# Batch normalization without the copy, with the mask on the last tile alone, on 49 tiles in place of 56, and with the shift in a buffer of its own

## The diff under test

The first copy to `tn` is dropped and the sums are taken from `hn` itself. The mask multiplies only tile 48 (128 x 16), in place, before the first sum and after the subtraction. The sums and the four passes over `hn` (subtract, square, multiply, add) take 49 tiles in place of 56. Beta is loaded into a new buffer `beta` of 64 bytes per partition, ahead of gamma's load, and its use waits for that load alone.

```diff
         part = sb("part", [128, D])
         mean = sb("mean", [128, D])
 
-        def column_mean_vector():
-            V.wait_ge(*vd.now())
-            V.tensor_tensor(tn[:, :, :], tn[:, :, :], bc(valid[:, :], D, 2), ALU.mult).then_inc(*vd.up())
-            V.wait_ge(*vd.now())
-            V.tensor_reduce(part[:, :], tn[:, :, :].rearrange("p j f -> p f j"), X, ALU.add).then_inc(*part_up.up())
+        beta_b = sb("beta", [128, D])
+        beta_up = again(row_sums)
+
+        def beta_sync(w):
+            SP.dma_start(beta_b[:, :], w.rearrange("(a n) -> a n", a=1).to_broadcast([128, D])).then_inc(*beta_up.up(16))
+
+        def mask_last_vector(x):
+
+            V.tensor_tensor(x[:, JT - 1, :], x[:, JT - 1, :], valid[:, JT - 1:JT].to_broadcast([128, D]), ALU.mult).then_inc(*vd.up())
+            V.wait_ge(*vd.now())
+
+        def column_mean_vector(x):
+            V.tensor_reduce(part[:, :], x[:, 0:JT, :].rearrange("p j f -> p f j"), X, ALU.add).then_inc(*part_up.up())
             V.wait_ge(*mean_up.next())
...
         def batchnorm_vector():
-            V.tensor_copy(tn[:, :, :], hn[:, :, :]).then_inc(*vd.up())
-            column_mean_vector()
-            V.tensor_tensor(hn[:, :, :], hn[:, :, :], bc(mean[:, :], NJ, 1), ALU.subtract).then_inc(*vd.up())
-            V.wait_ge(*vd.now())
-            V.tensor_tensor(tn[:, :, :], hn[:, :, :], hn[:, :, :], ALU.mult).then_inc(*vd.up())
-            column_mean_vector()
+            x = hn[:, 0:JT, :]
+            mask_last_vector(hn)
+            column_mean_vector(hn)
+            V.tensor_tensor(x, x, bc(mean[:, :], JT, 1), ALU.subtract).then_inc(*vd.up())
+            V.wait_ge(*vd.now())
+            mask_last_vector(hn)
+            V.tensor_tensor(tn[:, 0:JT, :], x, x, ALU.mult).then_inc(*vd.up())
+            V.wait_ge(*vd.now())
+            column_mean_vector(tn)
...
-            V.tensor_tensor(hn[:, :, :], hn[:, :, :], bc(mean[:, :], NJ, 1), ALU.mult).then_inc(*vd.up())
-            V.wait_ge(*vd.now())
-            V.wait_ge(*row_up.next(16))
-            V.tensor_tensor(hn[:, :, :], hn[:, :, :], bc(row_b[:, :], NJ, 1), ALU.add).then_inc(*vd.up())
-            V.wait_ge(*vd.now())
-            V.nop().then_inc(*row_used.up())
+            V.tensor_tensor(x, x, bc(mean[:, :], JT, 1), ALU.mult).then_inc(*vd.up())
+            V.wait_ge(*vd.now())
+            V.wait_ge(*beta_up.next(16))
+            V.tensor_tensor(x, x, bc(beta_b[:, :], JT, 1), ALU.add).then_inc(*vd.up())
...
             if n < 2:
+                beta_sync(io["L3_gnn_bn_beta"][n, :])
                 row_sync(io["L3_gnn_bn_gamma"][n, :])
                 batchnorm_vector()
                 batchnorm_tensor()
                 batchnorm_scalar()
-                row_sync(io["L3_gnn_bn_beta"][n, :])
             relu_vector()
```

## What the kernel has to compute

```python
def _batchnorm(x, gamma, beta):
    mean = jnp.mean(x, axis=0)
    var = jnp.mean(jnp.square(x - mean), axis=0)
    return (x - mean) * jax.lax.rsqrt(var + BN_EPS) * gamma + beta
...
    h = _nnconv(h, src, dst, edge_attr, edge_w[i], edge_b[i], root_w[i], root_b[i])
    h = _batchnorm(h, bn_gamma[i], bn_beta[i])
    h = jax.nn.relu(h)
```

## The kernel as it stood

| what | us |
|---|---|
| time, median of 3 runs | 10775.51 (10771.48 to 10777.37) |
| the profiled execution's own time | 10777.9 |
| its span | 10776.6 |
| VectorE busy in the span | 8952.4 (83%) |
| TensorE busy in the span | 9609.3 (89%) |
| DMA of q1, share of 16 engines' span | 26.9% |
| DMA of q10, share of 16 engines' span | 26.3% |

### One profiled run, no edit

The page is one execution under the profiler, slowest core; times in us unless marked ns, Lnnn a source line. Parts: engine busy times, 40 slices in busy tenths (PEclk is TensorE's granted clock), DMA queues, the critical chain, the costliest instruction groups (busy, mean ns, idle before and its releaser), DMA issues. The chain is left out here.

```text
span 10776.6 us, 171404 instructions
## 1 busy us (share of the span) xinstructions
PE 9609.3 (89%) x43662; PEld 6840.5 (63%) x43662; DVE 8952.4 (83%) x14186; ACT 8081.3 (75%) x14354; POOL 6941.8 (64%) x6233
## 2 busy tenths in 40 slices
PE   6999999999999179988996688888799979988997
PEld 2444444444444157767885577778688768876886
DVE  7999999999998788975555799999488858876886
ACT  4888888888887058867884688888488858866885
POOL 4555555556564557776776777776377667766776
PEclk8999999999999589989997899999799989989998
DMA  3555555555555378877994111111599979988995
GB/s 116 193 198 199 196 194 196 199 199 197 195 197 190 111 253 309 309 250 247 287 287 147 47 46 45 46 46 35 174 337 332 302 227 338 340 263 262 338 337 190
DMA packets 756893, 2256.63 MB, mean 209 GB/s; under 512 B 278665, under 2 KB 426782, under 8 KB 679934
## 3 DMA queue, kind: packets, MB, share of 16 engines
q1 hardware_dynamic: 395150, 984.91, 26.9%
q10 hardware_dynamic: 161280, 1027.68, 26.3%
q0 software_dynamic: 200304, 242.20, 8.9%
HBM read 1321.84 MB, written 932.33 MB: 209 GB/s over the span
## 5 line engine op out<-in xcount | busy, mean ns | idle before, releaser
L632 POOL DMA_INDIRECT h<-in_x,idx x1568 | 1774.9, 1132 | 1485.0 <-ACT PX L765 952.3
L765 ACT ACTIVATE PX<-PX,h 128x16 f32<-128x16 f32 x9408 | 1924.2, 297 | 0.1
L2181 PE MATMUL PS<-mhr,lhs 128*128 128x392 f32 x6272 | 1247.9, 355 | 193.8 <-DVE lhs L2345 193.8
L2148 POOL DMA_INDIRECT myg<-node_table,mix x784 | 1133.3, 1446 | 399.1 <-issue 237.9
L2244 ACT ACTIVATE mhr<-mhb 128x1568 fp32r<-128x1568 bf16 x784 | 1141.9, 1505 | 275.4 <-DVE mhb L2335 240.8
L2181 PEld LDWEIGHTS PS<-mhr,lhs 128*128 128x128 f32 x6272 | 1141.5, 192 | 276.2 <-ACT mhr L2244 216.8
L1660 PEld LDWEIGHTS PS<-every_weight,dstf 128*128 128x128 f32 x8960 | 1214.0, 190 | 118.3 <-issue 17.4
L1660 PE MATMUL PS<-every_weight,dstf 128*128 128x144 f32 (+1 forms) x8960 | 1242.9, 282 | 8.6 <-DVE dstf L1793 8.2
L1634 POOL DMA_INDIRECT c0yg<-node_table,c0ix x672 | 693.3, 1032 | 405.4 <-POOLq L1984 198.4
L1711 ACT ACTIVATE r1hot<-r1hb 128x3584 fp32r<-128x3584 bf16 x224 | 715.8, 3196 | 207.5 <-PE PS L1650 117.5
L1634 POOL DMA_INDIRECT r0yr<-node_table,r0ix x672 | 713.7, 1062 | 236.7 <-issue 159.9
(11 more groups left out here) (441 smaller groups left out, 21848.3 us busy)
## 6 DMA issues: line engine op xcount, KB each, us to landing
softmax_maxima<-M SPq DMA_DIRECT2D x196, 1024.0 KB, 5.3
softmax_denominators<-ST SPq DMA_DIRECT2D x196, 1024.0 KB
softmax_numerators<-ST SPq DMA_DIRECT2D x196, 1024.0 KB
one_hot_rows_of_sources<-r0hb ACTq DMA_DIRECT2D x224, 896.0 KB
r1hb<-one_hot_rows_of_sources ACTq DMA_DIRECT2D x224, 896.0 KB
c0hb<-one_hot_rows_of_sources ACTq DMA_DIRECT2D x224, 896.0 KB
c1hb<-one_hot_rows_of_sources ACTq DMA_DIRECT2D x224, 896.0 KB
c2hb<-one_hot_rows_of_sources ACTq DMA_DIRECT2D x224, 896.0 KB
```

Of the source, the lines that this page charges most:

```text
L632: PO.indirect_dma_start(h[b.k][:, q, :], None, io["x"], bass.IndirectOffsetOnAxis(ap=idx[b.k][:, q:q + 1], axis=0))\
L765: act = S.activation(PX[b.k][:, 1, t, D * i:D * i + D], PX[b.k][:, 0, t, D * i:D * i + D], ACT.Copy, scale=h[b.k][:, t, i:i + 1])
L2148: PO.indirect_dma_start(yg[b.k][:, q, :], None, table8, bass.IndirectOffsetOnAxis(ap=ix[b.k][:, q:q + 1], axis=0)).then_inc(m_g[b.k], 16)
L2181: mm = PE.matmul(PS[:, 6 + k, 0:A7 // 2], lhs[(G * b.k + q) % 2][:, 2 * two + r, part, :], hr[(2 * G * b.k + j) % 4][:, r, k * A7 // 2:(k ...
```

## On the chip

The edit hardly moved the run time (-0.17%).

The change takes the kernel from 10774.66 us to 10756.47 us (medians of 20 runs each), 18.2 us less; the ratio is 0.9983 with a 95% interval of 0.9976 to 0.9990. The likeliest case of the prediction was 10766 us with a range from 10757; so the time lies just under the range, and the saving is nearly twice the 9.7 us that were summed.

The account below looks back on a forecast made before the run. The prediction took the kernel, where the change acts, to be bound by one serial VectorE chain. Its terms summed to 4.85 us saved per normalization, 9.7 us for both, giving 10766 us with a range of 10757 to 10774.

Parts of the forecast that it names:

- The likeliest case of the prediction: Whole kernel: a real gain too small to pass 0.2%, at 10766 us; chance of within 0.2% 0.90.
- the 9.7 us that were summed: Both batch normalizations: saving from copy, mask, reduction, passes, beta's wait and a dropped signal, 4.85 us each.
- The new buffer's effect on later stages: Later convolutions: the 64-byte buffer moves their buffers; no term in the sum, only a possible loss of 1% per stage.
- the way to the slow side: Convolution stages losing 1% each by moved buffers: 20 or 30 us, ending about 10796 us; slower by over 0.2%: 0.04.
- The chain of the normalization: Serial VectorE work in each batch normalization: 4.85 us shorter, 9.7 us for both.
- the two full masks: Masks in each normalization: 1.13 us slots shrink to 128x16 operations, 0.92 us saved each, 1.84 for both.
- the copy: Start of each normalization: dropping the copy saves its slot of 0.66 us.
- the reductions: Sums in each normalization: 1.65 us shrinks by at most an eighth, about 0.2 us, 0.4 for both.
- the four passes: Passes in each normalization: 1.09 us over 56 tiles becomes 0.98 over 49, about 0.45 us for all four.
- the wait of 1.43 us for beta: Before beta's addition in each normalization: the wait goes but for a gap of 0.03 us, saving 1.4 us.
- every microsecond of this come off the end: Both normalizations: each microsecond cut from the VectorE chain shortens the kernel, twice, since the next convolution's table needs the output.
- What holds the loop: Convolution stages: DMA engines 0.92 busy over some 1015 us, named as what moved buffers could slow by 1%.

Follow-up runs that it names:

- the two halves measured alone: The change with beta in an existing buffer, nothing moved: 10764.63 us. The kernel before plus an unused 64-byte buffer: 10765.16 us.

## Review

### Why the prediction was right about the chain and wrong about the time

**The main cause.** The gain of 18.2 us has two parts of some 10 us each. One is the shorter chain of the batch normalizations: with beta loaded into a buffer that already existed, so that no later buffer moved, the change took the kernel from 10775.4 to 10764.6 us. The other is the place of the widened one-hot rows that TensorE reads in the loops of the three convolutions. The new buffer of 64 bytes moves them by 64 bytes, and moving only these rows by 64 bytes, with the normalization left as it was, took the kernel from 10773.8 to 10763.0 us. Moving every other buffer of these convolutions by 64 bytes and leaving the rows gave 10775.6 us, no gain.

**The new buffer's effect on later stages: the step that failed.** The prediction knew that the 64 bytes move the buffers of later convolutions. It put this into the sum as nothing, and told of it only as the way to the slow side, by 1% in stages where it saw the DMA engines 0.92 busy. The move worked the other way, and by 0.4%: without the move the three loops took 896.7, 896.8 and 897.5 us, with it 893.0, 893.1 and 893.7, which is 3.7 + 3.7 + 3.8 = 11.2 us. That term was missing from the sum. The first loop took 899.3 us in the profiled execution of the kernel before, but 896.7 to 896.9 in three other kernels with the rows at the same place within 256 bytes, so 2.4 us of that one are not counted here. In that one loop ScalarE waited 13.5 us for loads of the one-hot rows, in those three 1.1 us at most.

**The chain of the normalization: right in its length, not in all of it reaching the end.** The prediction summed 4.85 us for each of the two. The trace has 15.11 us before and 10.27 us after, from the first operation to the relu, 4.84 us less, in the first. The terms came out as well: the two full masks of 1.09 us became two of 0.17, the copy of 0.63 is gone, the reductions went from 1.65 to 1.46, the four passes from 1.09 to 0.98, and the wait of 1.43 us for beta is gone. The prediction had every microsecond of this come off the end. The next convolution does wait for this chain, but from the last gather of one loop to the first of the next it took 135.0 and 135.8 us before and 130.9 and 132.3 after, which is 4.1 + 3.5 = 7.6 us and not 9.7. In these executions over half of the difference lies in TensorE's matmuls that make the table of the next convolution, right behind the relu. These are those of the third convolution and the granted clock about them, before and then after:

```profile
9740.31 15.67 PE L1459 MATMUL PS<-c2wide,xT 128*128 128x288 f32 x56 [1.27 <-DVE xT L1151]
9742.00:9744.00 2.00, 2.00 (x6) 1.43 (x5) 0.65 (x1) 0.00 (x0) 0.00 (x0) 0.50 0.00 0
9744.00:9746.00 2.00, 2.00 (x10) 1.58 (x9) 1.55 (x3) 0.00 (x0) 0.00 (x0) 0.99 0.00 0
```

```profile
9716.44 16.60 PE L1459 MATMUL PS<-c2wide,xT 128*128 128x288 f32 x56 [1.28 <-DVE xT L1151]
9720.00:9722.00 2.00, 2.00 (x6) 1.43 (x5) 1.27 (x1) 0.00 (x0) 0.00 (x0) 0.50 0.00 0
9722.00:9724.00 2.00, 2.00 (x10) 1.58 (x9) 1.05 (x4) 0.00 (x0) 0.00 (x0) 0.98 0.45 134
```

The first row of each three is the start and the length of these 56 matmuls; the number before the last two of the other rows is the granted clock of a stretch of 2 us. Before, the clock rose from 0.50 (1.2 GHz) to 1.00 (2.4 GHz) some 3.7 us after these matmuls had begun; after the change it rose some 5.6 us after they had begun, and they took 0.9 us longer. For the table of the second convolution they took 16.09 and then 16.38 us. The shorter chain without the moved rows gave 16.14 and 16.38, and the five kernels with moved buffers and the long chain gave 15.44 to 15.99. Why the clock rose later was not tried.

**What holds the loop: misread.** The prediction named only the DMA engines as what a moved buffer could slow, from their share of 0.92 in the whole stretch; in the loop itself the share is 1.00. But in the loop's own row TensorE is busy for 893.9 of 896.7 us, at a granted clock of 1.00 (2.4 GHz). With nothing moved but the rows that TensorE reads, its busy time in that loop fell to 891.1 us for the same matmuls and the loop to 893.9, while the DMA engines, whose buffers kept their places within 256 bytes, went from 332 to 333 GB/s. GpSimd's busy time fell too, but it does not touch these rows, and ScalarE, which writes them, took 3203 ns on average for each of its writes before and after. So TensorE's matmuls on these rows set the loop's length, and a full DMA share stood beside it. A rival by transfers was tried: with all buffers 96 bytes higher, the one-hot rows were loaded to addresses that are multiples of 256, and the loops took 893.4 to 893.9 us, no less than with 64 bytes. The Trainium skill (DMA: Bandwidth & Descriptors, How a descriptor splits into AXI transactions) has a descriptor that does not start at a multiple of 256 bytes begin with a transaction from the multiple below it. By that rule rows of 7168 bytes would take 28 transactions in place of 29 with the 96 bytes and still 29 with the 64, an estimate; the gain came with the 64, so it is not the rule that decides here.

**What does not quite add up.** The chain's 9.7 us and the loops' 11.2 would make 20.9, and the two halves measured alone make 10.8 + 10.2 = 21.0 us, against 18.2 for the whole. With the 7.6 us that reached the start of the next loops in place of 9.7, the traces give 18.8 us. What is left is far smaller than the intervals of these ratios, about 10 us to either side.

### What to carry to other kernels

A new buffer, however small, moves what is allocated behind it; before a gain or loss of a tenth of a per cent is put down to the code that changed, look at stages that ran before that code, and run the old code with the buffer alone and the new code without it. In a loop where two engines are full, a full share does not tell which one sets the length; move or change what only one of them touches. Here the loop followed the rows that TensorE reads, and the DMA engines moved the same bytes in less time at a share of 1.00. And when a chain is cut short, read what arrives at the start of the next stage: here it was 7.6 of 9.7 us.

### What the runs showed of the hardware

In one loop the same matmuls, at the same granted clock of 1.00 (2.4 GHz), kept TensorE busy for 893.6 to 894.0 us with the widened one-hot rows (the moving operand) starting 160 bytes past a multiple of 256, and for 890.1 to 891.1 us with them 224 bytes past one; with a start at a multiple of 256, where all other buffers had moved too, it was 890.6. These are the loops of the second convolution in all eight kernels. The median of the matmul is no safe sign of it: it was 396, 394 and 398 ns for these three places, and the last is as fast a loop as the second. Three places are all that was seen. Why the matmuls are slower at the first, by the place alone or by meeting ScalarE's writes into the other of the two buffers, was not tried and stays open.
